# Attention block with output stage: where Q groups and the output stage start in a query block's timetable

## What was changed

In blocks w = 1 and 2 only Q groups 0 and 1 of the next block are laid at its start; groups 2 to 7 become due at s0 + 16 fc - 15, one step after the scores of head pair fc - 2 are complete. Where Q groups 3 to 7 stood among the groups of the output stage there are now gaps (four, of two steps). The output stage (Y, X, F) begins at step s0 + 15 in blocks 1, 2 and 3 of both batch elements; it began at s0 + 14, and in the last block at s0 + 13. Block w = 0 is laid as before. No arithmetic, transfer or buffer is changed.

```diff
--- before.py
+++ after.py
@@ -180,25 +180,28 @@
                 self.lay(g, s0 + fc * NST + lead, s0 + (fc + 1) * NST - 1)
         elif w < 3:
             q = [("Q", b, w + 1, fc) for fc in range(NFC)]
-            self.lay([q[0], q[1], q[2]], s0, s0 + 12)
-            self.lay([*y[0], *y[1], q[3], *x[0], q[4], *f[0], *y[2], *x[1], q[5], *f[1], *y[3],
-                      *x[2], q[6], *f[2], *x[3], q[7], *f[3]], s0 + 14, s0 + 127)
+            self.due += [(s0 + 16 * fc - 15, [q[fc]]) for fc in range(2, NFC)]
+            self.due.sort()
+            self.lay([q[0], q[1]], s0, s0 + 14)
+            gap = ("gap", 2)
+            self.lay([*y[0], *y[1], gap, *x[0], gap, *f[0], *y[2], *x[1], gap, *f[1], *y[3], *x[2],
+                      gap, *f[2], *x[3], gap, *f[3]], s0 + 15, s0 + 127)
         elif b + 1 < NB:
             gap = ("gap", 2)
-            self.lay([], s0, s0 + 12)
+            self.lay([], s0, s0 + 14)
             self.lay([*y[0], *y[1], *x[0], gap, *f[0], *y[2], *x[1], gap, *f[1], *y[3], *x[2], gap,
-                      *f[2]], s0 + 14, s0 + 94)
+                      *f[2]], s0 + 15, s0 + 94)
             self.lay([*x[3]] + [("K", b + 1, 0, i) for i in range(4)] + [*f[3], ("Q", b + 1, 0, 0)]
                      + [("V", b + 1, 0, i) for i in range(8)], s0 + 94, s0 + 126)
         else:
             gap = ("gap", 2)
             n = NIT - 4
-            self.lay([], s0, s0 + 10)
+            self.lay([], s0, s0 + 14)
             yl, xl, fl = [[[(k, n + i, h) for h in range(2)] for i in range(2)] for k in "YXF"]
             self.lay([*y[0], *y[1], gap, *x[0], gap, *f[0], *y[2], *x[1], gap, *f[1], *y[3]],
-                     s0 + 13, s0 + 72)
+                     s0 + 15, s0 + 73)
             self.lay([*x[2], gap, *f[2], *yl[0], *x[3], gap, *f[3], *yl[1], *xl[0], gap,
-                      *fl[0], ("gap", 4), *xl[1], gap, *fl[1]], s0 + 73, s0 + 126)
+                      *fl[0], ("gap", 4), *xl[1], gap, *fl[1]], s0 + 74, s0 + 126)
 
     def services(self):
         self.dve = [[] for _ in range(NG + len(self.tail) + 1)]
```

## The program it belongs to

```python
def attn(x, Wk, Wq, Wv, Wu, bu):               # 16 heads of 64, EMB 1024
    keys    = x @ jnp.triu(Wk).T
    queries = x @ jnp.tril(Wq).T
    values  = x @ Wv.T
    dot = jnp.einsum('bqhs,bkhs->bhqk', queries, keys) / 8.0
    att = jax.nn.softmax(dot, axis=-1)
    out = jnp.einsum('bhqk,bkhs->bqhs', att, values).reshape(b, t, e)
    return out @ Wu.T + bu

def ffn(x, weight, disha):                     # R = 64
    pooled = x.reshape(*x.shape[:-1], x.shape[-1] // R, R).sum(axis=-2)
    return jnp.einsum('bsd,od->bso', x, weight) + pooled @ disha

x = x + layernorm(attn(layernorm(x)))          # x: (16, 2048, 1024) f32
x = x + layernorm(ffn(layernorm(x)))
```

## The kernel as it stood

| | before |
|---|---|
| time, median of 3 (lowest to highest), us | 1402.87 (1399.98 to 1403.99) |
| profiled execution, us | 1405.83 |
| its span, slowest core (all cores), us | 1404.2 (1393.3 to 1404.2) |
| PE busy | 1237.3 us, 88% |
| ACT busy | 1044.7 us, 74% |
| DVE busy | 763.5 us, 54% |
| mean granted PE clock, per core | 0.963 to 0.970 |
| chain that ended last | PE 61%, DVE 12%, ACT 11%, issue 9%, DMA 4% |

### Profiler output for the unedited kernel

The page is one execution under the profiler, slowest core; times in us unless marked ns, Lnnn a source line. Parts: engine busy times, 40 slices in busy tenths (PEclk is TensorE's granted clock), DMA queues, the critical chain, the costliest instruction groups (busy, mean ns, idle before and its releaser), DMA issues.

```text
span 1404.2 us, 42247 instructions; the slowest of 8 cores (1393.3 to 1404.2 us)
## 1 busy us (share of the span) xinstructions
PE 1237.3 (88%) x15474; PEld 651.0 (46%) x15680; DVE 763.5 (54%) x1547; ACT 1044.7 (74%) x1075; POOL 122.4 (9%) x237
## 2 busy tenths in 40 slices
PE   2589999799988999998999999879998999998974
PEld 1356565444444444444655555444444444444431
DVE  4433333367765776656446554535554556376755
ACT  5446667889888889988655555678998999987750
POOL 2111100010010110000000000000000000000000
PEclk9799999999999999999999999988999999999997
DMA  8434542323242332532122111031213111212120
GB/s 218 101 41 59 74 62 39 95 62 99 77 123 68 92 90 93 138 91 68 57 53 38 47 23 36 7 82 43 54 41 97 36 48 40 86 50 57 47 76 31
DMA packets 86644, 96.13 MB, mean 68 GB/s; under 512 B 53424, under 2 KB 67760, under 8 KB 86448
## 3 DMA queue, kind: packets, MB, share of 16 engines
q1 hardware_dynamic: 73776, 75.58, 17.9%
q0 software_dynamic: 12672, 17.83, 9.2%
HBM read 82.38 MB, written 28.84 MB: 79 GB/s over the span
## 4 chain that ended last, share of the span: by engine, by line
PE 61%; DVE 12%; ACT 11%; issue 9%; DMA 4%; POOL 1%; DVEq 1%; another core or an unknown queue 0%; ACTq 0%; POOLq 0%; SPq 0%
PE psO L547 16%; PE psS L518 15%; ACT pt L725 11%; PE psF L599 8%; PE psF L631 6%; PE psF L640 6%; PE psF L576 4%; PE psF L587 3%; DMA o_b<-obt 1%; DVE yt L814 1%; DMA aot<-o_b 1%; DVE fy L933 1%; DVE lnx L802 1%; PE psF L608 1%; DVE ft L820 1%
## 5 line engine op out<-in xcount | busy, mean ns | idle before, releaser
L725 ACT ACTIVATE pt<-psS 128x1024 bf16<-128x1024 f32 x1024 | 1006.4, 1031 | 275.5 <-PE psS L521 241.4
L547 PE MATMUL psO<-vp,pt 128*128 128x65 bf16 x8192 | 438.6, 196 | 0.8 <-ACT pt L725 0.5
L518 PE MATMUL psS<-qf,kfm 64*128 64x256 bf16 x2048 | 402.1, 277 | 31.5 <-ACT pt L725 16.8
L547 PEld LDWEIGHTS psO<-vp,pt 128*128 128x128 bf16 x8192 | 313.9, 99 | 221.4 <-issue 221.2
L521 PE MATMUL psS<-qf,kfm 64*128 64x256 bf16 x2048 | 404.1, 278 | 0.0
L518 PEld LDWEIGHTS psS<-qf,kfm 64*128 64x128 bf16 x2048 | 116.4, 94 | 318.9 <-issue 300.9
L631 PE MATMUL psF<-wut,aot 128*128 128x512 bf16 x420 | 129.0, 389 | 21.3 <-DMA aot<-o_b 15.1
L640 PE MATMUL psF<-wft,lnx 128*128 128x512 bf16 x412 | 126.3, 383 | 5.1 <-DVE lnx L802 1.8
L599 PE MATMUL psF<-wvb,lnxt 128*128 128x256 bf16 x1024 | 128.4, 276 | 0.0
L521 PEld LDWEIGHTS psS<-qf,kfm 64*128 64x128 bf16 x2048 | 114.0, 94 | 0.0
L779 DVE CAST vp<-psF 128x512 bf16<-128x512 f32 x64 | 44.4, 694 | 114.3 <-PE psF L599 114.3
(11 more groups left out here) (83 smaller groups left out, 881.9 us busy)
## 6 DMA issues: line engine op xcount, KB each, us to landing
xt<-x SPq DMA_DIRECT2D x60, 512.0 KB, 3.9
out<-xt SPq DMA_DIRECT2D x32, 512.0 KB, 2.7
aot<-o_b SPq DMA_DIRECT2D x30, 256.0 KB, 3.3
o_b<-obt SPq DMA_DIRECT2D x56, 128.0 KB, 2.4
wvb<-wv POOLq DMA_DIRECT2D x8, 512.0 KB, 5.2
ln_b<-lnt SPq DMA_DIRECT2D x16, 256.0 KB, 2.3
lnxt<-ln_b SPq DMA_DIRECT2D x16, 256.0 KB, 4.6
yt<-x SPq DMA_DIRECT2D x4, 512.0 KB, 6.6
```

Source lines behind the costliest of these rows:

```text
L518: e.matmul(ps[:, i * 256:(i + 1) * 256], kfm[0:64, k0:k0 + 128], qf[0:64, q0:q0 + 256], start=(i == 0), stop=True, tile_position=(0, 0), s ...
L547: m = e.matmul(ps[:, c0:c0 + 65], p[:, h * 512 + i * 256 + qb * 128: h * 512 + i * 256 + (qb + 1) * 128], vp[:, v0:v0 + 65], start=(kc == ...
L725: e.activation(pt[s % 4][:, :], psS[s % 2][:, :], AF.Exp, scale=SCALE).then_inc(p_exp, 1)
```

## On the chip

The kernel now needs 0.7% more time.

The changed kernel took 1413.46 us (median of 7, lowest 1411.87) against 1403.99 us; the ratio of the two is 1.007, 95% interval 1.0053 to 1.0087. It is about 10 us slower where 15 us less was forecast. The profiled execution took 1414.01 us. Each median is over seven executions, of which two of the kernel before and one of the changed kernel ran in a slower state, and the ratio is formed without those.

The account below looks back on a forecast made before the run. TensorE was taken to bound the kernel inside a block (93.88 of 100 us busy). 27 us gained, less 2.6 (Q matmuls), 8 (gaps) and 1.5 (remaining aot wait), gave about 15 us net: 1388 us, range 1377 to 1398.

Parts of the forecast that it names:

- the wait for aot: At the start of blocks 1 and 2, the first Y waits for aot four times, 15.1 us in all; nearly all goes.
- 27 us of waits and slow clock go.: At the starts of blocks 1 and 2, nearly all of 20.3 us of waits and 7 us of slow clock goes.
- The wait for masked Q weights: At the start of blocks 1 and 2, a Q group waits twice for its masked weights, 5.2 us; nearly all goes.
- the 7 us of slow clock: After TensorE's stops the granted clock is 0.50, about 1.8 us lost each time, 4 x 1.8 = 7 us; nearly all goes.
- block 3, which has no such wait: Block 3, laid without leading Q groups, already starts that way: TensorE 5.92 of 6 us busy at clock 1.00.
- VectorE no longer blocks on a ring slot, so A's store starts earlier.: VectorE's 22.8 us of ring slot blocking, 8 times, goes, so A's store and the aot load start earlier.
- Given back: 2.6 us for the moved Q matmuls and 8 us for the gaps.: Group 2's matmuls in TensorE-bound steps cost 2.6 us over 4 blocks; squeezing work around four two-step gaps costs 8 us.
- the prediction's own price of 0.25 us: Estimated cost of each of 32 gap steps, where TensorE has less fill and other steps hold more: 8 us.
- The way to a slower time that it named: Denser fill between gaps makes VectorE evict late, TensorE stops, clock drops: 6 us per block in four, 1411 us; slower 0.05.
- VectorE's mean busy share: VectorE, 74.75 of 100 us busy inside a block, would evict late under the denser fill between the gaps.
- Y begins a step later.: At the block start, A's store and the aot load start earlier while Y begins a step later; no separate size.

## Afterwards

### Why the prediction was wrong

The main cause of the measured outcome: with the Q groups moved to fixed steps, groups that fill a PSUM buffer within a step or two (Q, A and X) meet VectorE just when layernorm work is queued ahead of their evictions, and TensorE stops. That costs time in blocks 1 and 2 of the second batch element, which took 5.8 and 4.9 us more. TensorE's stops there, outside the first four steps with Y, grew by 4.0 and 3.2 us (3.1 to 7.1 and 3.5 to 6.7 us), and fuller steps (more of them with two fill matmuls of 512 columns, more of them with none) account for 2.3 us in each, by the median times of steps with equal fill. With only that layernorm work put behind the evictions around four places of each block (steps 56, 86, 97 and 115), and TensorE's program unchanged, the kernel took 1402.84 instead of 1413.46 us, and the stops at the four places went from 5.3 and 4.8 us in the two blocks to at most 0.4. That was somewhat more than the change had added, since the kernel before has stops of its own. And the wait for aot, the larger part of what the change was to remove, stayed.

Point by point:

1. **"27 us of waits and slow clock go."** This is the step that failed. It had two parts. The wait for masked Q weights, 5.2 us, did go. The wait for aot, put at 15.1 us, and with it most of the 7 us of slow clock, did not: 13.3 us on the slowest core, median 12.4 over the cores against 10.9. The prediction took the third Q group to be what held A back, so that A's store and the load of aot would start earlier. They didn't. A still stands behind Q groups 0 and 1, at steps 5 to 7 instead of 5 and 6 of the block, and its tile was ready 0.7 to 1.5 us later than before, counted from the start of the block; the load of aot was issued 13.5 to 15.9 us after that start, against 14.6 to 15.3 us before (medians over the cores, by block). The first Y begins at step 15 instead of 14, so the eight steps between A and Y are the same. The prediction also took block 3, which has no such wait, for the same layout; there A stands at steps 2 and 3, and its store ahead of the reload of x in SyncE's queue. With A laid at steps 2 and 3 in blocks 1 and 2 as well, the wait fell to 0.4 us on the slowest core and the time by 16.2 us, to 1397.25 us. So the wait and its slow clock could be removed, but by another edit, and they were worth 16 us and not the 22 us (15.1 + 7) of the forecast.

2. **"VectorE no longer blocks on a ring slot, so A's store starts earlier."** VectorE's 22.8 us on the ring slot went, and nothing came of it: its wait for Y groups grew from 48.0 to 92.8 us. It was idle time of an engine that is not the bottleneck. What held A's store in the second batch element was the queue of SyncE: the reload of x waits there for the store of out, and in block 1 of that element A's store was issued 1.9 us (changed) or 3.7 us (before) after its tile was ready; in the first element it followed after 0.1 us in both kernels, and only the step of A made it late. With the reload alone put behind A's store, the changed kernel took 1403.31 us and the wait for aot fell to a median of 4.1 us; with A early but the reload ahead again, the wait was 6.4 us and the time 1406.57 us. The Trainium skill, page "DMA: Bandwidth & Descriptors", section "Issuing engines are not separate DMA queues", says that transfers issued by any engine interleave on the same 16 DMA engines. All of these transfers are issued by SyncE, so this case shows the sharing and not that the issuing engine makes no difference: the 128 KB store took 3.85 us to the issue that waits for it with the 512 KB reload issued just ahead of it and 1.8 us without.

3. **"Given back: 2.6 us for the moved Q matmuls and 8 us for the gaps."** The size of 10.6 us was close, partly by luck. By the medians of steps with 0, 1, 2 and 3 units of fill (0.88, 0.90, 1.11 and 1.33 us), the steps of blocks 1 and 2 of both elements went from 518.0 to 529.4 us, 11.4 us more. But the change lays five gaps of two steps in each of these blocks, in the places of Q groups 3 to 7, and not four; with 40 gap steps the prediction's own price of 0.25 us gives 10 us for the gaps and 12.6 us in all. No run took the gaps out, so the price of the fuller steps is read from the step times alone.

4. **The way to a slower time that it named came about in part**, though it was given a chance of 0.05. It named late evictions between the gaps, TensorE stopping and its clock dropping each time, at 6 us per block in four blocks. The stops grew by 4.0 and 3.2 us in two blocks, those of the second element. In the first element there was no net change: the fuller steps cost 3.4 us a block, and the steps at which the weights came late, 3.0 and 3.2 us above the price, were gone. The clock mostly held: of the stops at evictions in the second element only that of 1.71 us at step 97 of block 1 was followed by the slow clock, on three cores of eight. VectorE's mean busy share (75 of 100 us), which the prediction gave as the reason for late evictions, is not what decides: the loss came where VectorE was less busy (60 of 100 us in the second element before the change), and it is the order of its queue at single steps that made TensorE wait.

5. **"Y begins a step later."** The later start of the output stage, made alone, left the time at 1402.90 us. The new placement of the Q groups with the gaps, made alone, took 1412.24 us.

In sum: the forecast had 27 us going and about 12 coming back. In blocks 1 and 2 of both elements fuller steps brought 11.4 us and stops in the second element 7.2 us, the end of the late weights took 6.2 us away, and the rest came to -1.4 us; these blocks took 11.0 us more, the others about 1 us less, and the outcome is +10 us. Removing the stops gave 10.6 us and removing the wait for aot 16.2 us, each by itself, with the other left as it was. Both together were not tried.

### What to carry to other kernels

In a static schedule, the first small unit of side work in a step that another engine paces is nearly free (here 0.88 us became 0.90 us), and an empty step is a unit lost: before work is pulled together, count the empty, single and double steps and price them from the trace. For each group that moves, look at what stands ahead of its eviction in the evicting engine's queue at that step, above all where two groups fill both buffers within two steps. When a wait for data is to go, follow the chain back issue by issue, to the queue of the engine that issues the store; an earlier producer gives little if its store stands behind an issue that waits for something else. When two edits each bring the time back, look in each trace at what went: here one removed stops at evictions and another a wait for a load, and both kernels took about 1403 us.

### What the runs showed of the hardware

- A stop of TensorE of 1.71 us, the same on all eight cores, was followed by the slow clock (0.50) for 3.4 us on three of them and not on the other five. On the slowest core the mean granted clock was 0.57 over 1038 to 1042 us, with 30 matmuls where an undisturbed 4 us at clock 1.00 held 57. The 4.29 us wait at the start of the block was followed by 0.50, and none of the stops of 0.8 to 1.6 us at evictions in blocks 1 and 2 of the second element was.
- Removing 12 to 13 us of waits for aot gave 16.2 us of time, so by this estimate the slow clock behind them cost about 1 us per wait; the prediction's estimate of 1.8 us each was too high.
- A store of 128 KB took 1.8 us to the issue that waits for it where no load of 512 KB was issued beside it (a store of 512 KB had been issued 3.4 us ahead), 3.85 and 5.5 us where one had been issued 0.4 us ahead of it, and 5.2 us between a store of 512 KB 0.6 us ahead and a load of 512 KB 2.2 us behind.
